# A graph attention layer on one core: queries ahead of scores and rectifiers on ScalarE, head sums and clip ahead of quotient and last sum on VectorE

## The chip, the cores and the metric

The kernel runs on one core of a Trainium2 chip. The metric is the time of one execution on the device, in microseconds (us). The engines are TensorE (PE, its weight loads PEld), VectorE (DVE), ScalarE (ACT), GpSimd (POOL) and SyncE (SP). Each runs its own instructions in the order written and waits at semaphores for the others.

## The reference

There are 50,000 nodes with 96 features, 25,000 edges sorted by target node, 8 heads of 12 features.

```python
h = jnp.maximum(_layernorm(x, axis=-1), 0.0)
Q_h, K_h, V_h = h @ Wq + bq, h @ Wk + bk, h @ Wv + bv      # (N, 8, 12)
E = edge_attr @ We + be
score = K_h[src] * Q_h[dst] / sqrt(12) * E
score = exp(clip(score.sum(-1, keepdims=True), -5.0, 5.0))
wV = segment_sum(V_h[src] * score, dst)
Z = segment_sum(score, dst)
out = x + wV / (Z + 1e-06)
```

## The kernel before

Edges come in tiles of 128, two tiles at a time (a tile pair, j = 0 to 97): tile j of the first half and tile j of the second half of the list. For each pair these stages follow one another:

- GpSimd (L302) gathers the rows of both end nodes by index, four gather instructions per pair, up to 14 pairs ahead.
- VectorE takes their moments (L472, stats). Once per two pairs it combines them (L480 to L489, up to dvar); ScalarE makes the spread (L312, L315) and VectorE refines it in small Newton steps (L495 to L513, nwt, rstd, nmr).
- ScalarE normalizes and rectifies (L324, hb), four instructions per pair.
- TensorE turns node and edge rows (L377), ScalarE copies the result (L333, tT), TensorE projects keys, values, queries and edge features (L386).
- ScalarE copies the queries (L339, qs). VectorE multiplies keys and queries (L519, kq), then the edge features (L524, kqe), sums within each head (L529, ssum) and clips (L536, clip). ScalarE takes the exponential (L344, into msgs), VectorE multiplies the values with it (L540, msgs).
- VectorE builds the mask that says which of 384 nodes an edge's target is (L549, hot, and L551, carry). TensorE sums messages and scores per node with it (L407, L410); the last pair has its own sums (L403).
- ScalarE reads the sums of the scores (L349, zeps), VectorE takes the reciprocal (L559, zinv), multiplies (L563, the quotient, written back to the accumulators) and adds x (L570, xw). SyncE stores the rows.

The stages of different pairs are interleaved. Each engine has a loop over i, written by hand, that calls every stage for a pair at a fixed distance from i. In VectorE's `work(i)` the products, head sums and clip are for pair i, the messages for i - 1, reciprocal, quotient and last sum for i - 2, the moments for i + 5. `group(stage, i + n)` calls a stage only where i + n is even, so with `group(newton1, i + 3)` the Newton steps are in odd i, and the combination of the moments is in even i. "Odd pair" and "even pair" below mean i.

Two semaphores tie consecutive pairs together. The accumulators are one set only: `sums(j)` on TensorE waits until xw of pair j - 1 is done (`rows_ok`), and zeps of pair j waits for `sums(j)` (`acc_ok`). The queries are held twice. The exponential for pair i (`scores`) waits for the clip of pair i.

Of the kernel before, what the change touches and what calls it, by code (L numbers as in the profile page):

```python
# [5 lines left out]
def gnn_edge_attention(nc, x, src, dst, edge_attr, wq, bq, wk, bk, we, be, wv, bv, out):  # L6
# [39 lines left out]
    with ctx:  # L46
# [76 lines left out]
        def ps_p(b, lo, hi):  # L123
            return ps[:, 2 + 2 * b:4 + 2 * b, lo:hi]
# [62 lines left out]
        def need(eng, s, value):  # L187
            if value > 0:
                eng.wait_ge(s, value)

        def at(stage, j):
            if 0 <= j < PR:
                stage(j)

        def group(stage, j):

            if 0 <= j < PR and j % 2 == 0:
                stage(j // 2)
# [108 lines left out]
        @block.scalar  # L307
        def _(act):
            def spread(g):
                b = g % 2  # L310
                act.wait_ge(stat_ok, g + 1)
                nc.scalar.activation(lnv[:, b, :], dvar[:, b, :], ACT.Ln, bias=eps[:, :],  # L312
                                     scale=1.0 / D).then_inc(ln_ok, 1)
                act.wait_ge(ln_ok, g + 1)
                nc.scalar.activation(rst0[:, b, :], lnv[:, b, :], ACT.Exp, scale=-0.5).then_inc(rst0_ok, 1)  # L315

            def relu(j, half):
                b = j // 2 % 2
                if half == 0:
                    act.wait_ge(norm_ok, j // 2 + 1)  # L320
                    need(act, turned, j - 1)
                for k in range(2):
                    n = 4 * (j % 2) + 2 * half + k
                    last = nc.scalar.activation(hb[:, j % 2, 2 * half + k, :], (xs, xd)[half][:, j % RING, k, :],  # L324
                                                ACT.Relu, bias=nmr[:, b, n:n + 1], scale=rstd[:, b, n:n + 1])
                if half == 1:
                    last.then_inc(h_ok, 1)

            def turn(j):
                b = j % 2  # L330
                act.wait_ge(turned, j + 1)
                need(act, proj_ok, j - 1)
                nc.scalar.activation(tT[0:D, b, :, :], ps[0:D, 0:2, 0:3 * P], ACT.Copy).then_inc(t_ok, 1)  # L333

            def queries(j):
                b = j % 2
                act.wait_ge(proj_ok, j + 1)
                need(act, kq_ok, j - 1)
                nc.scalar.activation(qs[:, b, :, :], ps_p(b, 2 * D, 3 * D), ACT.Copy,  # L339
                                     scale=float(HD) ** -0.5).then_inc(q_ok, 1)  # L340

            def scores(j):
                act.wait_ge(clip_ok, j + 1)
                nc.scalar.activation(msgs[:, 2 * j:2 * j + 2, D:C], clip[:, j % 2, :, :], ACT.Exp).then_inc(exp_ok, 1)  # L344

            def z_up(j):
                act.wait_ge(acc_ok, j + 1)
                need(act, zinv_ok, j)
                nc.scalar.activation(zeps[:, :, :], acc[:, :, D:C], ACT.Copy, bias=1e-6).then_inc(zeps_ok, 1)  # L349

            for j, k in ((0, 0), (1, 0), (1, 1)):
                for side, a in enumerate((src, dst)):
                    lo = (k * PR + j) * P
                    act.dma_start(idx0[:, side, k, j:j + 1], a[lo:lo + P].unsqueeze(1)).then_inc(idx0_in[j], 16)
            nc.scalar.preload_act_table_set("natural_log_exp_and_others")
            act.wait_ge(blank, 2)
            for i in range(-4, PR + 2):
                at(z_up, i - 2)
                at(turn, i + 2)
                at(scores, i)  # L360
                at(lambda j: relu(j, 0), i + 3)
                at(lambda j: relu(j, 1), i + 3)
                at(queries, i + 1)
                group(spread, i + 4)

        @block.tensor
# [84 lines left out]
        def _(dve):  # L451
# [14 lines left out]
            def moments(j, half):  # L466
                b = j // 2 % 2
                if half == 0:
                    dve.wait_ge(gathered[j % RING], (j // RING + 1) * 64)
                part = (xs, xd)[half]  # L470
                for k in range(2):
                    last = V.bn_stats(stats[:, b, 4 * (j % 2) + 2 * half + k, :], part[:, j % RING, k, :])  # L472
                if half == 1:
                    last.then_inc(stat_s, 1)
# [68 lines left out]
            def onehots(j, k):  # L543
                b = j % 2
                if j == PR - 1:
                    return
                if k == 0:
                    need(dve, acc_ok, j - 1)
                V.tensor_scalar(hot[:, b, k, :], woff[:, :], drel[:, 2 * j + k:2 * j + k + 1], None, ALU.is_equal)  # L549
                if k == 1:  # L550
                    V.tensor_copy(carry[:, b, :, 0], tail[:, 2 * j:2 * j + 2]).then_inc(onehot_ok, 1)  # L551
# [20 lines left out]
            def work(i):  # L572
                at(times_q, i)
                at(messages, i - 1)
                group(newton0, i + 3)
                at(z_inverse, i - 2)
                at(times_e, i)
                group(newton1, i + 3)
                at(means, i - 2)
                at(head_sums, i)  # L580
                group(newton2, i + 3)
                at(finish, i - 2)
                at(clips, i)
                group(shifts, i + 3)
                at(lambda j: onehots(j, 0), i)
                at(lambda j: onehots(j, 1), i)
                at(lambda j: moments(j, 0), i + 5)
                at(lambda j: moments(j, 1), i + 5)
                group(halves, i + 4)
                group(spreads, i + 4)  # L590
# [69 lines left out]
            for i in range(-5, 0):  # L660
                work(i)
                if i == -5:
                    dve.wait_ge(viol_sum, 1)
                    V.tensor_copy(bad[:, :], ps[:, 7, 0:1]).then_inc(prep, 1)
            for i in range(PR + 2):
                work(i)
                if 1 <= i < 7:
                    last = last_onehot(i - 1)
                    if i == 6:
                        last.then_inc(last_ok, 1)  # L670
# [55 lines left out]
```

## Time and profile before

| | us |
|---|---|
| runs, median (lowest to highest) | 545.92 (545.73 to 546.61) |
| profiled execution, its own time | 545.05 |
| its span | 543.1 |
| VectorE busy | 478.9 (88%) |
| TensorE busy | 447.2 (82%) |
| GpSimd busy | 376.9 (69%) |
| ScalarE busy | 302.8 (56%) |

In the 40 slices of the span VectorE is at nine tenths or more from the fifth to near the end, and TensorE's granted clock is at its upper level until the last two slices. The chain of work that ended last names GpSimd for 58% and time between its instructions for 22%. Such a chain is followed back from the end; where an engine never waits, it stays on it, whether or not anyone waits for that engine. The list of waits says who does.

### The profile page before, as it was taken

Reading aid. Unit: us, or ns where it says so; the run is one execution under the profiler, and the core shown is the slowest. Engines: PE = TensorE matmul, PEld = TensorE weight load, DVE = VectorE, ACT = ScalarE, POOL = GpSimd, SP = SyncE. Lnnn points to the kernel's source line nnn. Section 1 sums busy time; section 2 is a strip of 40 time slices with the busy share of each in tenths; the row PEclk is TensorE's granted clock in tenths of the full one; section 3 lists DMA queues with packets and bytes.
Section 4 is the critical chain, followed back from the end, with each engine's and each line's share of the span. In section 5 each row is a group of like instructions: output and inputs, shape, how many; then the busy total and the mean of one; then the engine's idle time right before and its main releaser. Section 6 shows DMA issues by size and latency. Waiting matters only on the chain.

```text
span 543.1 us, 12498 instructions
## 1 busy us (share of the span) xinstructions
PE 447.2 (82%) x3356; PEld 412.2 (76%) x3356; DVE 478.9 (88%) x1965; ACT 302.8 (56%) x883; POOL 376.9 (69%) x403
## 2 busy tenths in 40 slices
PE   1279888888898888888889889888888888988865
PEld 0278787787887887878878878778878878878855
DVE  6468999999999999999999999999999999999862
ACT  0364566565566566656656656655655655666510
POOL 6777777777777777777777777777777777775000
PEclk9999999999999999999999999999999999999986
DMA  4733765756657557575575665755757557555311
GB/s 102 183 76 103 200 161 157 201 161 186 173 160 210 158 164 202 163 203 161 160 200 162 183 179 161 210 155 155 218 156 205 150 162 209 161 158 154 99 66 43
DMA packets 96583, 87.86 MB, mean 162 GB/s; under 512 B 39676, under 2 KB 90242, under 8 KB 96514
## 3 DMA queue, kind: packets, MB, share of 16 engines
q1 hardware_dynamic: 83106, 67.78, 42.9%
q0 software_dynamic: 12544, 19.29, 14.9%
q8 instruction: 27, 0.44, 0.4%
q14 instruction: 42, 0.34, 0.2%
q10 hardware_dynamic: 864, 0.00, 0.1%
HBM read 58.12 MB, written 28.90 MB: 160 GB/s over the span
## 4 chain that ended last, share of the span: by engine, by line
POOL 58%; issue 22%; DVE 12%; ACT 4%; PE 3%; DMA 1%; SPq 0%; ACTq 0%
POOL xs L302 29%; POOL xd L302 29%; DVE xw L570 3%; ACT hb L324 2%; DVE zinv L559 2%; DVE ssum L529 1%; PE ps L403 1%; DVE stats L472 1%; PE ps L407 1%; DVE hot L549 1%; DMA xd<-in_x_dram,idx 1%; DVE kqe L524 1%; DVE kq L519 1%; DVE ps L563 1%; ACT lnv L312 1%
## 5 line engine op out<-in xcount | busy, mean ns | idle before, releaser
L407 PE MATMUL ps<-msgs,hot 128*128 128x104 f32 x1164 | 184.2, 282 | 60.5 <-DVE xw L570 60.5
L302 POOL DMA_INDIRECT xs<-in_x_dram,idx x196 | 188.6, 962 | 60.7 <-issue 59.4
L302 POOL DMA_INDIRECT xd<-in_x_dram,idx x196 | 186.6, 952 | 59.7 <-issue 59.7
L407 PEld LDWEIGHTS ps<-msgs,hot 128*128 128x128 f32 x1164 | 154.4, 193 | 73.3 <-issue 73.3
L386 PEld LDWEIGHTS ps<-w_all,tT 97*128 97x128 f32 x1176 | 163.1, 195 | 24.0 <-issue 24.0
L386 PE MATMUL ps<-w_all,tT 97*128 97x96 f32 (+1 forms) x1176 | 176.0, 301 | 4.1 <-DVE msgs L540 2.3
L344 ACT ACTIVATE msgs<-clip 128x16 f32<-128x16 f32 x98 | 21.2, 216 | 146.6 <-DVE clip L536 146.6
L333 ACT ACTIVATE tT<-ps 96x768 f32<-96x768 f32 x98 | 79.0, 806 | 25.6 <-PE ps L377 25.2
L377 PE MATMUL ps<-ident,hb 128*96 128x128 f32 x392 | 72.5, 281 | 9.3 <-ACT hb L324 9.3
L324 ACT ACTIVATE hb<-xs,nmr,rstd 128x96 f32<-128x96 f32 x196 | 79.4, 452 | 1.0 <-DVE nmr L513 0.8
L324 ACT ACTIVATE hb<-xd,nmr,rstd 128x96 f32<-128x96 f32 x196 | 79.4, 452 | 0.0
L410 PE MATMUL ps<-msgs,carry 128*128 128x104 f32 x384 | 74.5, 276 | 0.0
L563 DVE TENSOR_TENSOR ps<-ps,zinv 128x576 f32<-128x576 f32 x98 | 73.9, 754 | 0.1
L570 DVE TENSOR_TENSOR xw<-ps,xw 128x576 f32<-128x576 f32 x98 | 73.3, 748 | 0.1
L549 DVE TENSOR_SCALAR hot<-woff,drel 128x384 f32<-128x384 f32 x194 | 72.7, 416 | 0.0
L410 PEld LDWEIGHTS ps<-msgs,carry 128*128 128x128 f32 x384 | 58.6, 193 | 0.0
L559 DVE RECIPROCAL zinv<-zeps 128x48 f32<-128x48 f32 x98 | 43.5, 444 | 13.7 <-ACT zeps L349 13.7
L377 PEld LDWEIGHTS ps<-ident,hb 128*96 128x96 f32 x392 | 47.5, 135 | 10.3 <-ACT hb L324 5.3
L377 PE MATMUL ps<-ident,ea 128*96 128x128 f32 x196 | 54.9, 280 | 0.0
L519 DVE TENSOR_TENSOR kq<-ps,qs 128x192 f32<-128x192 f32 x98 | 34.7, 354 | 22.5 <-ACT qs L339 21.8
L472 DVE BATCH_NORM_STATS2 stats<-xs 128x6 f32<-128x96 f32 x196 | 40.1, 245 | 11.7 <-DMA xd<-in_x_dram,idx 11.7
L472 DVE BATCH_NORM_STATS2 stats<-xd 128x6 f32<-128x96 f32 x196 | 39.1, 239 | 0.0
(86 smaller groups left out, 341.8 us busy)
## 6 DMA issues: line engine op xcount, KB each, us to landing
xw<-in_x_dram SPq DMA_DIRECT2D x196, 144.0 KB
out_dram<-xw SPq DMA_DIRECT2D x196, 144.0 KB
ea<-in_edge_attr_dram SPq DMA_DIRECT2D x27, 336.0 KB
xs<-in_x_dram,idx POOLq DMA_INDIRECT x196
xd<-in_x_dram,idx POOLq DMA_INDIRECT x196
ea<-in_edge_attr_dram SPq DMA_DIRECT2D x1, 288.0 KB
erow<-in_src_dram SPq DMA_DIRECT2D x1, 49.0 KB
erow<-in_dst_dram SPq DMA_DIRECT2D x1, 49.0 KB
```

The source lines that it names most:

```text
L302: nc.gpsimd.indirect_dma_start(into[:, j % RING, k, :], None, x[:, :], bass.IndirectOffsetOnAxis(ap=which, axis=0),).then_inc(gathered[j % ...
L324: last = nc.scalar.activation(hb[:, j % 2, 2 * half + k, :], (xs, xd)[half][:, j % RING, k, :], ACT.Relu, bias=nmr[:, b, n:n + 1], scale=r ...
L333: nc.scalar.activation(tT[0:D, b, :, :], ps[0:D, 0:2, 0:3 * P], ACT.Copy).then_inc(t_ok, 1)
L377: last = nc.tensor.transpose(ps[0:D, k, part * P:(part + 1) * P], what, ident[:, :])
L386: last = nc.tensor.matmul(ps[:, 2 + 2 * b + k, lo:hi], tT[:, b, k, part * P:(part + 1) * P], w_all[:, lo:hi], start=True, stop=True)
L407: last = nc.tensor.matmul(to, hot[:, b, k, s * P:(s + 1) * P], msgs[:, 2 * j + k, :], start=True, stop=not goes_on)
L410: last = nc.tensor.matmul(to, carry[:, b, k, :], msgs[:, 2 * j - 2 + k, :], start=False, stop=True)
L472: last = V.bn_stats(stats[:, b, 4 * (j % 2) + 2 * half + k, :], part[:, j % RING, k, :])
L549: V.tensor_scalar(hot[:, b, k, :], woff[:, :], drel[:, 2 * j + k:2 * j + k + 1], None, ALU.is_equal)
L559: V.reciprocal(zinv[:, :, :], zeps[:, :, :]).then_inc(zinv_ok, 1)
L563: V.tensor_tensor(by_head(acc[:, :, 0:D]), by_head(acc[:, :, 0:D]), wide(zinv[:, :, :]), ALU.mult).then_inc(mean_ok, 1)
L570: V.tensor_tensor(slot, acc[:, :, 0:D], slot, ALU.add).then_inc(rows_ok, 1)
```

## The change

On ScalarE the copy of the queries of pair i + 1 is called ahead of the exponential of pair i and the rectifiers of pair i + 3, and no longer behind them. On VectorE the head sums of pair i stand ahead of the quotient of pair i - 2, and the clip of pair i ahead of the last sum of pair i - 2. The Newton steps keep their place in the text, so `newton2` now stands ahead of the quotient and `shifts` (nmr) ahead of the last sum. The instructions themselves are the same.

```diff
                 at(turn, i + 2)
+                at(queries, i + 1)
                 at(scores, i)
                 at(lambda j: relu(j, 0), i + 3)
                 at(lambda j: relu(j, 1), i + 3)
-                at(queries, i + 1)
                 group(spread, i + 4)
...
                 at(times_e, i)
                 group(newton1, i + 3)
-                at(means, i - 2)
                 at(head_sums, i)
                 group(newton2, i + 3)
-                at(finish, i - 2)
+                at(means, i - 2)
                 at(clips, i)
                 group(shifts, i + 3)
+                at(finish, i - 2)
```

VectorE, an even pair in the steady part of the loop, as a difference; ps<-ps,zinv is the quotient, xw the last sum:

```order
 L559 RECIPROCAL zinv<-zeps 128x48 [waits zeps_ok]
 L524 TENSOR_TENSOR kqe<-ps,kq 128x192 [waits kq_ok]
-L563 TENSOR_TENSOR ps<-ps,zinv 128x6x96 [waits zinv_ok]
-L529 TENSOR_REDUCE ssum<-kqe 128x16 [waits kqe_ok]
+L529 TENSOR_REDUCE ssum<-kqe 128x16 [waits kqe_ok]
+L563 TENSOR_TENSOR ps<-ps,zinv 128x6x96 [waits zinv_ok]
+L536 TENSOR_SCALAR clip<-ssum 128x16 [waits sum_ok]
 L570 TENSOR_TENSOR xw<-ps,xw 128x576 [waits xw_in6,mean_ok]
-L536 TENSOR_SCALAR clip<-ssum 128x16 [waits sum_ok]
```

The head sums now follow the instruction that makes their input, and the clip stands between quotient and last sum.

VectorE, an odd pair, with the Newton steps in it:

```order
-L563 TENSOR_TENSOR ps<-ps,zinv 128x6x96 [waits zinv_ok]
-L529 TENSOR_REDUCE ssum<-kqe 128x16 [waits kqe_ok]
-L507 SCALAR_TENSOR_TENSOR rstd<-nwt,rst 128x8 [waits nw1]
+L529 TENSOR_REDUCE ssum<-kqe 128x16 [waits kqe_ok]
+L507 SCALAR_TENSOR_TENSOR rstd<-nwt,rst 128x8 [waits nw1]
+L563 TENSOR_TENSOR ps<-ps,zinv 128x6x96 [waits zinv_ok]
+L536 TENSOR_SCALAR clip<-ssum 128x16 [waits sum_ok]
+L513 SCALAR_TENSOR_TENSOR nmr<-msum,rstd 128x8 [waits rstd_ok]
 L570 TENSOR_TENSOR xw<-ps,xw 128x576 [waits xw_in5,mean_ok]
-L536 TENSOR_SCALAR clip<-ssum 128x16 [waits sum_ok]
-L513 SCALAR_TENSOR_TENSOR nmr<-msum,rstd 128x8 [waits rstd_ok]
```

Clip and nmr, which stood behind the last sum, are ahead of it.

ScalarE, one pair in the steady part, before:

```order
L333 ACTIVATE tT<-ps 96x768 [waits proj_ok,turned]
L344 ACTIVATE msgs<-clip 128x2x8 [waits clip_ok]
L324 ACTIVATE hb<-xs,nmr,rstd 128x96 [waits turned,norm_ok]
L324 ACTIVATE hb<-xs,nmr,rstd 128x96
L324 ACTIVATE hb<-xd,nmr,rstd 128x96 x2
L339 ACTIVATE qs<-ps 128x192 [waits kq_ok,proj_ok]
```

and with the change:

```order
L333 ACTIVATE tT<-ps 96x768 [waits proj_ok,turned]
L339 ACTIVATE qs<-ps 128x192 [waits kq_ok,proj_ok]
L344 ACTIVATE msgs<-clip 128x2x8 [waits clip_ok]
L324 ACTIVATE hb<-xs,nmr,rstd 128x96 [waits turned,norm_ok]
L324 ACTIVATE hb<-xs,nmr,rstd 128x96
L324 ACTIVATE hb<-xd,nmr,rstd 128x96 x2
```

The copy of the queries moved from behind the rectifiers to the place ahead of the exponential.

## Rows read from the trace of the kernel before

**Rows 1.** The waits: who waited for whom, us in total, times, longest.
```profile
PE ps L407 <- DVE xw L570: 60.5, 95, 2.7
...
DVE kq L519 <- ACT qs L339: 21.8, 45, 1.2
...
DVE zinv L559 <- ACT zeps L349: 13.7, 5, 7.5
DVE stats L472 <- DMA xd<-in_x_dram,idx: 11.7, 7, 5.2
```

**Rows 2.** Timeline of VectorE, work of an odd tile pair: start us, us, operation.
```profile
302.54 0.44 DVE L559 RECIPROCAL zinv<-zeps 128x48 f32<-128x48 f32 x1
...
303.19 0.75 DVE L563 TENSOR_TENSOR ps<-ps,zinv 128x576 f32<-128x576 f32 x1
303.86 0.34 DVE L529 TENSOR_REDUCE ssum<-kqe 128x16 f32<-128x192 f32 x1
...
304.19 0.75 DVE L570 TENSOR_TENSOR xw<-ps,xw 128x576 f32<-128x576 f32 x1
...
304.93 0.19 DVE L513 SCALAR_TENSOR_TENSOR nmr<-msum,rstd 128x8 f32<-128x8 f32 x1
305.04 0.74 DVE L549 TENSOR_SCALAR hot<-woff,drel 128x384 f32<-128x384 f32 x2
```

**Rows 3.** Timeline of VectorE, the even pair that follows, up to the next quotient.
```profile
306.94 0.36 DVE L519 TENSOR_TENSOR kq<-ps,qs 128x192 f32<-128x192 f32 x1 [0.45 <-ACT qs L339]
...
307.48 0.44 DVE L559 RECIPROCAL zinv<-zeps 128x48 f32<-128x48 f32 x1
307.84 0.30 DVE L524 TENSOR_TENSOR kqe<-ps,kq 128x192 f32<-128x192 f32 x1
308.05 0.75 DVE L563 TENSOR_TENSOR ps<-ps,zinv 128x576 f32<-128x576 f32 x1
308.71 0.34 DVE L529 TENSOR_REDUCE ssum<-kqe 128x16 f32<-128x192 f32 x1
308.98 0.75 DVE L570 TENSOR_TENSOR xw<-ps,xw 128x576 f32<-128x576 f32 x1
309.64 0.17 DVE L536 TENSOR_SCALAR clip<-ssum 128x16 f32<-128x16 f32 x1
309.71 0.74 DVE L549 TENSOR_SCALAR hot<-woff,drel 128x384 f32<-128x384 f32 x2
...
311.73 0.17 DVE L489 SCALAR_TENSOR_TENSOR dvar<-mdif,m 128x8 f32<-128x8 f32 x1
...
312.62 0.44 DVE L559 RECIPROCAL zinv<-zeps 128x48 f32<-128x48 f32 x1
```

**Rows 4.** Timeline of all engines near the end, where no gathers are left.
```profile
518.27 0.45 DVE L559 RECIPROCAL zinv<-zeps 128x48 f32<-128x48 f32 x1 [1.10 <-ACT zeps L349]
...
519.77 0.75 DVE L570 TENSOR_TENSOR xw<-ps,xw 128x576 f32<-128x576 f32 x1
...
520.66 0.44 PE L407 MATMUL ps<-msgs,hot 128*128 128x104 f32 x2 [1.14 <-DVE xw L570]
...
522.70 0.21 ACT L349 ACTIVATE zeps<-ps 128x48 f32<-128x48 f32 x1 [1.64 <-PE ps L407]
522.94 0.45 DVE L559 RECIPROCAL zinv<-zeps 128x48 f32<-128x48 f32 x1 [1.09 <-ACT zeps L349]
```

**Rows 5.** Timeline of VectorE, first pair: neighbours that need each other's result.
```profile
32.48 0.36 DVE L524 TENSOR_TENSOR kqe<-ps,kq 128x192 f32<-128x192 f32 x1
32.87 0.35 DVE L529 TENSOR_REDUCE ssum<-kqe 128x16 f32<-128x192 f32 x1
```

**Rows 6.** Timeline of GpSimd: gather instructions, a long one early, two plain ones.
```profile
48.65 1.14 POOL L302 DMA_INDIRECT xd<-in_x_dram,idx  x1 [0.30 <-issue]
...
303.67 0.95 POOL L302 DMA_INDIRECT xd<-in_x_dram,idx  x1 [0.30 <-issue]
304.92 0.98 POOL L302 DMA_INDIRECT xs<-in_x_dram,idx  x1 [0.30 <-issue]
```

## The prediction

> **What bounds the kernel now.** I read three views: who waited for whom, the timeline of VectorE over one round of two tile pairs, and the timeline of all engines at the end.
>
> The waits name two short stalls that recur [rows 1]. VectorE stands 45 times ahead of the product with the queries (kq), 21.8 us in all, and TensorE stands 95 times ahead of the segment sums, for VectorE's last sum (xw), 60.5 us. VectorE waits for the quotient's input only 5 times, and for a gather 7 times. So gathers arrive in time nearly always.
>
> The work repeats every two tile pairs, since the layer-norm steps run once per two. I measure a round from one reciprocal (zinv) to the same one two pairs later: 302.54 to 312.62, 10.08 us [rows 2, 3]. It has four legs:
> - A, odd pair, zinv to the end of xw: 304.19 + 0.75 - 302.54 = 2.40 us [rows 2].
> - B, from there to the even pair's zinv: 307.48 - 304.94 = 2.54 us; the 0.45 us wait for the queries lies in it [rows 2, 3].
> - C, even pair, zinv to the end of xw: 308.98 + 0.75 - 307.48 = 2.25 us [rows 3].
> - D, from there to the odd zinv: 312.62 - 309.73 = 2.89 us [rows 3]. VectorE works without a visible gap up to dvar, and ScalarE makes the spread from that.
>
> The reader should also see a loop through three engines. The sums of tile pair j need the accumulators that xw of pair j-1 has freed, and zinv of pair j needs those sums. Near the end it runs with nothing else in its way [rows 4]: xw ends at 519.77 + 0.75 = 520.52, TensorE starts at 520.66, ScalarE takes the denominators at 522.70, and zinv starts at 522.94. From xw to zinv that is 2.42 us, whatever VectorE does meanwhile. In leg B this path has 2.54 - 2.42 = 0.12 us of slack. The kq wait hides it: almost as soon as that wait goes, the loop is late.
>
> **The change, part by part.** No instruction is added or removed. What counts is which ones stand between zinv and xw, because all of them lie in the loop.
>
> 1. ScalarE takes the queries first. TensorE makes their projection ahead of the sums, and at the sums it stands idle until xw is done [rows 1]; so the projection is over by then, about when the clip now comes, and the queries run in time in which ScalarE waited. VectorE's 0.45 us at kq goes, because by my account the queries no longer stand behind the rectifiers. Alone this is worth at most the 0.12 us of slack per round, since leg B is then the loop.
>
> 2. In leg B clip and nmr no longer follow xw. They took 0.07 us (309.64 to 309.71, clip) and 0.11 us (304.93 to 305.04, nmr) of VectorE's queue [rows 2, 3]. VectorE alone would need 2.54 - 0.45 - 0.18 = 1.91 us. The loop needs 2.42, so leg B is 2.42, a gain of 0.12, and VectorE waits 0.51 us at zinv in place of 0.45 at kq.
>
> 3. Leg C gets longer. The head sums now follow kqe at once and need its result. Where two such neighbours stand with nothing between, the second starts 0.03 us after the first has ended (32.48 + 0.36 = 32.84, next at 32.87) [rows 5]; neighbours with nothing to wait for overlap (kqe at 307.84 lasts 0.30, the next starts at 308.05, 0.09 before its end) [rows 3]. So the even pair runs: kqe ends at zinv + 0.66; head sums at 0.69; means 0.27 later (308.71 to 308.98), at 0.96; clip at 0.96 + 0.66 = 1.62; xw would start at 1.69, but needs the quotient, which ends at 0.96 + 0.75 = 1.71, so 1.74; its end is 2.49. Before it was 2.25: +0.24 us.
>
> 4. Leg A gets longer too. Head sums at 0.69 (one small Newton step fills most of the gap after kqe); the step to the next large instruction is 0.33 us (303.86 to 304.19, with a Newton step in it), so means is at 1.02; clip 0.67 later (303.19 to 303.86), at 1.69; nmr at 1.76; xw at 1.87, ending at 2.62 [rows 2]. Before 2.40: +0.22 us.
>
> 5. Leg D loses the clip that stood behind xw, 0.07 us: 2.89 to 2.82.
>
> The round: 2.62 + 2.42 + 2.49 + 2.82 = 10.35 us against 10.08, +0.27 us. There are 98 tile pairs, so 49 rounds; the first pairs still wait for gathers [rows 1] and the last one has its own ending, so I count 47: 47 x 0.27 = 12.7 us. From the profiled execution's 545.05 us this gives 557.7. The median of the runs before is 0.87 above that execution, so I forecast 558.6 us.
>
> The bound on the stalls in 3 and 4. In the sum they cost about 0.12 + 0.05 us in C and 0.04 in A, 0.21 per round. At the least they cost nothing, which leaves +0.06 per round; at most each hand-over costs twice, +0.48. I take the value of rows 5, which show the same two instructions as neighbours.
>
> Here a page speaks against the row. In rows 5 the second instruction starts 0.39 us after the first, against 0.21 for kqe and an unrelated successor in rows 3. The Trainium skill, "VectorE: DVE Perf Modes", section on the DRAIN, says that a semaphore between chained VectorE instructions costs nothing extra, since the pipe is emptied after each anyway. By that rule the sum would be 47 x 0.06 = 2.8 us instead of 12.7. The overlapped starts in rows 3 speak for the row.
>
> **The rivals.**
> - The stalls cost nothing: +0.06 per round, 545.92 + 2.8 = 548.7 us. For it: two products of this size are in flight anyway. Against it: rows 5.
> - Faster, because the loop does not bind. If sums and denominators came less than 1.91 us after xw, leg B would be VectorE's own, and the round 10.08 - 0.45 + 0.21 = 9.84. Then the gather stream decides: a gather instruction every 1.25 us (303.67 to 304.92) [rows 6], eight in a round, 10.00 us. 47 x 0.08 = 3.8 us less: 542.1 us. It decides from the point at which TensorE's sums take under some 1.5 us. Against it: 2.42 us in rows 4, on a TensorE that had waited 1.14 us and was free to start.
> - An even trade: the wait moves from kq to zinv at the same length (0.45 against 0.51), and fewer small instructions end up in the loop than I think: 546 us.
> - Much slower, because hot, clip and the gathers meet in another phase. A gather instruction takes 0.95 us, but 1.14 where it met a mask instruction [rows 6], 0.19 more. GpSimd has time for that; if VectorE paid the like once per pair where it is on the loop, hence twice a round less what it pays now, I put 0.2 us per round on top: 47 x 0.47 = 22.1, 568.0 us. Nothing in the rows says that the new order meets them more often.
>
> The rows show the gathers stretched by 0.19 us. The Trainium skill, "SBUF — State Buffer", section "Who interferes with whom", has an exclusive lock there, with the later one blocked for the whole instruction. With it each meeting would cost up to one whole mask instruction on one of the two, which is the last rival; the 0.19 us agrees with a part of one.
>
> **How the numbers follow.** Forecast 0.72; stalls free 0.05; even trade 0.05; loop not binding 0.08; contention 0.10. The forecast's own range: half the stalls is 47 x 0.105 = 5 us less, 0.1 us of contention per round 5 us more, so 553.6 to 563.6. Stretched halfway to the rivals on both sides it is 552 to 567, which leaves out about 2 in 10. A measurement of this kernel tells a difference of about 0.2% from none, 1.1 us. Faster by more than that: 0.08; within it: 0.05; slower: 0.72 + 0.05 + 0.10 = 0.87.
>
> **What would show each step.** Right: the kq wait is gone from the list, and in its place VectorE waits some 47 times at zinv for the denominators, 0.5 us each, only in even pairs; zinv to zinv over two pairs is 10.35 us; in the timeline the head sums start 0.03 us after kqe's end; the waits of clip's exponential on ScalarE shrink, and that brings nothing. Near the end, without gathers, the loop that was 4.67 us (518.27 to 522.94) [rows 4] is 2.49 + 2.42 = 4.91. Wrong: if kq still waits, ScalarE's move is not what I think; if zinv shows no wait, the loop does not bind; if VectorE waits for gathers throughout, the stream has become the bound.

## The result, and the profile after

| | us |
|---|---|
| changed kernel, median of 4 runs (lowest to highest) | 560.44 (559.17 to 561.21) |
| before, on the same chips | 545.83 (541.87 to 546.61) |
| ratio, 95% interval | 1.027 (1.0233 to 1.0306) |
| profiled execution | 559.17, span 557.4 |

The kernel is slower by 2.7%, 14.6 us. The forecast was 558.6 us, the range 552 to 567.

The waits of the changed kernel:

```profile
PE ps L407 <- DVE xw L570: 87.6, 95, 2.9
ACT qs L339 <- PE ps L386: 78.3, 92, 2.1
...
DVE zinv L559 <- ACT zeps L349: 37.6, 47, 6.4
...
DVE stats L472 <- DMA xd<-in_x_dram,idx: 10.0, 4, 5.5
```

The wait for the queries at kq, 45 times in [rows 1], is no longer in the list. In its place VectorE waits 47 times at the reciprocal (zinv) for the denominators, 37.6 us in all where it was 13.7; in the steady part these are waits of 0.51 to 0.54 us, in even pairs only. TensorE's wait for the last sum (xw) has grown from 60.5 to 87.6 us. ScalarE now waits for the projection of the queries, 78.3 us, with nobody behind it in the steady part.

VectorE in the changed kernel, an odd pair and the even pair behind it, up to the next quotient; it answers to [rows 2, 3]:

```profile
301.41 0.45 DVE L559 RECIPROCAL zinv<-zeps 128x48 f32<-128x48 f32 x1
301.78 0.29 DVE L524 TENSOR_TENSOR kqe<-ps,kq 128x192 f32<-128x192 f32 x1
...
302.11 0.35 DVE L529 TENSOR_REDUCE ssum<-kqe 128x16 f32<-128x192 f32 x1
...
302.46 0.75 DVE L563 TENSOR_TENSOR ps<-ps,zinv 128x576 f32<-128x576 f32 x1
303.12 0.16 DVE L536 TENSOR_SCALAR clip<-ssum 128x16 f32<-128x16 f32 x1
303.20 0.15 DVE L513 SCALAR_TENSOR_TENSOR nmr<-msum,rstd 128x8 f32<-128x8 f32 x1
303.28 0.74 DVE L570 TENSOR_TENSOR xw<-ps,xw 128x576 f32<-128x576 f32 x1
...
306.45 0.45 DVE L559 RECIPROCAL zinv<-zeps 128x48 f32<-128x48 f32 x1 [0.51 <-ACT zeps L349]
306.82 0.29 DVE L524 TENSOR_TENSOR kqe<-ps,kq 128x192 f32<-128x192 f32 x1
307.15 0.35 DVE L529 TENSOR_REDUCE ssum<-kqe 128x16 f32<-128x192 f32 x1
307.42 0.76 DVE L563 TENSOR_TENSOR ps<-ps,zinv 128x576 f32<-128x576 f32 x1
308.08 0.18 DVE L536 TENSOR_SCALAR clip<-ssum 128x16 f32<-128x16 f32 x1
308.20 0.76 DVE L570 TENSOR_TENSOR xw<-ps,xw 128x576 f32<-128x576 f32 x1
...
310.90 0.17 DVE L489 SCALAR_TENSOR_TENSOR dvar<-mdif,m 128x8 f32<-128x8 f32 x1
...
311.77 0.45 DVE L559 RECIPROCAL zinv<-zeps 128x48 f32<-128x48 f32 x1
```

The legs are: A, 301.41 to 303.28 + 0.74 = 304.02, 2.61 us; B, to 306.45, 2.43; C, to 308.20 + 0.76 = 308.96, 2.51; D, to 311.77, 2.81. Together 10.36 us, against 10.08 before. In the even pair the head sums start at 307.15, 0.04 us after kqe has ended (306.82 + 0.29).

The end, where no gathers are left; it answers to [rows 4]:

```profile
528.70 0.45 DVE L559 RECIPROCAL zinv<-zeps 128x48 f32<-128x48 f32 x1 [1.17 <-ACT zeps L349]
...
530.46 0.76 DVE L570 TENSOR_TENSOR xw<-ps,xw 128x576 f32<-128x576 f32 x1
...
531.37 0.44 PE L407 MATMUL ps<-msgs,hot 128*128 128x104 f32 x2 [0.77 <-DVE xw L570]
...
533.41 0.21 ACT L349 ACTIVATE zeps<-ps 128x48 f32<-128x48 f32 x1 [2.34 <-PE ps L407]
533.65 0.45 DVE L559 RECIPROCAL zinv<-zeps 128x48 f32<-128x48 f32 x1 [1.17 <-ACT zeps L349]
```

From one zinv to the next it is 4.95 us, where it was 4.67. From the end of xw (531.22) to zinv it is 2.43 us, before 2.42. All that was added lies between zinv and xw.

### The profile page after: what moved, and what is told of

It reads as the page before. It is cut to its first block, busy times and chain, and to the rows that moved or that the text cites. A ratio compares the mean times of both kernels' runs of the same rounds, so it can differ in the third digit from the quotient of the medians.

```text
span 557.4 us, 12498 instructions
## 1 busy us (share of the span) xinstructions
PE 435.3 (78%) x3356; PEld 412.1 (74%) x3356; DVE 487.7 (87%) x1965; ACT 303.0 (54%) x883; POOL 375.4 (67%) x403
## 4 chain that ended last, share of the span: by engine, by line
DVE 56%; PE 20%; issue 13%; ACT 7%; POOL 3%; DMA 1%; SPq 0%
PE ps L407 13%; DVE xw L570 12%; DVE zinv L559 7%; DVE hot L549 6%; DVE stats L472 6%; DVE ssum L529 6%; DVE kqe L524 4%; PE ps L410 4%; DVE clip L536 3%; ACT lnv L312 2%; ACT zeps L349 2%; ACT rst L315 2%; DVE dvar L489 1%; DVE mdif L480 1%; DVE ps L563 1%
## 5 line engine op out<-in xcount | busy, mean ns | idle before, releaser
L407 PE MATMUL ps<-msgs,hot 128*128 128x104 f32 x1164 | 184.9, 282 | 87.6 <-DVE xw L570 87.6
L302 POOL DMA_INDIRECT xs<-in_x_dram,idx x196 | 186.3, 950 | 60.6 <-issue 58.2
L386 PE MATMUL ps<-w_all,tT 97*128 97x96 f32 (+1 forms) x1176 | 173.0, 298 | 0.7 <-DVE msgs L540 0.5
L559 DVE RECIPROCAL zinv<-zeps 128x48 f32<-128x48 f32 x98 | 44.4, 453 | 39.7 <-ACT zeps L349 37.6
L339 ACT ACTIVATE qs<-ps 128x192 f32<-128x192 f32 x98 | 32.3, 330 | 82.0 <-PE ps L386 78.3
L549 DVE TENSOR_SCALAR hot<-woff,drel 128x384 f32<-128x384 f32 x194 | 74.4, 424 | 0.0
L349 ACT ACTIVATE zeps<-ps 128x48 f32<-128x48 f32 x98 | 19.8, 202 | 73.0 <-PE ps L407 64.8
L312 ACT ACTIVATE lnv<-dvar,eps 128x8 f32<-128x8 f32 x49 | 14.7, 301 | 54.9 <-DVE dvar L489 54.9
```

What stands on the lines that cost most here:

```text
L302: nc.gpsimd.indirect_dma_start(into[:, j % RING, k, :], None, x[:, :], bass.IndirectOffsetOnAxis(ap=which, axis=0),).then_inc(gathered[j % ...
L386: last = nc.tensor.matmul(ps[:, 2 + 2 * b + k, lo:hi], tT[:, b, k, part * P:(part + 1) * P], w_all[:, lo:hi], start=True, stop=True)
L407: last = nc.tensor.matmul(to, hot[:, b, k, s * P:(s + 1) * P], msgs[:, 2 * j + k, :], start=True, stop=not goes_on)
L559: V.reciprocal(zinv[:, :, :], zeps[:, :, :]).then_inc(zinv_ok, 1)
```

## The experiments

The legs below are medians over 26 rounds in the steady part (tile pairs 20 to 71), each taken from the timeline as above. "Time" is the median of the runs. A few rounds in which TensorE's granted clock was halved are a good microsecond longer; they move the time and not the medians. The mean of the 26 rounds is 10.35 us in the changed kernel, but 10.41 with VectorE's part alone and with the head sums put back, 10.43 with clip and nmr put back, 10.22 without carried sums and 10.14 with the product up.

| kernel | A | B | C | D | round | time | ratio to before (95%) |
|---|---|---|---|---|---|---|---|
| before | 2.39 | 2.55 | 2.24 | 2.89 | 10.07 | 545.8 | |
| changed | 2.61 | 2.43 | 2.52 | 2.78 | 10.34 | 560.4 | 1.027 (1.0233 to 1.0306) |
| ScalarE's part alone | 2.41 | 2.43 | 2.25 | 2.97 | 10.06 | 544.5 | 0.9973 (0.9949 to 0.9996) |
| VectorE's part alone | 2.61 | 2.43 | 2.52 | 2.79 | 10.35 | 559.1 | 1.0238 (1.0191 to 1.0285) |
| clip and nmr put back | 2.60 | 2.43 | 2.52 | 2.80 | 10.35 | 561.0 | 1.0294 (1.0255 to 1.0334) |
| head sums put back | 2.61 | 2.43 | 2.45 | 2.86 | 10.36 | 561.7 | 1.032 (1.0272 to 1.0367) |
| carry copy ahead of the head sums | 2.63 | 2.43 | 2.52 | 2.78 | 10.36 | 560.6 | 1.0289 (1.0265 to 1.0313) |
| mask in the loop | 2.94 | 2.43 | 2.88 | 2.43 | 10.67 | 577.0 | 1.0564 (1.0511 to 1.0616) |
| no carried sums | 2.61 | 1.98 | 2.52 | 2.79 | 10.00 | 551.3 | 1.0119 (1.0072 to 1.0167) |
| product and head sums up | 2.05 | 2.65 | 2.04 | 3.37 | 10.12 | 547.1 | 1.0022 (0.9998 to 1.0046) |
| the same, three gathers | 2.05 | 2.46 | 2.04 | 3.37 | 9.93 | 541.1 | 0.9926 (0.9893 to 0.9958) |
| product up | 2.23 | 2.43 | 2.17 | 3.21 | 10.07 | 549.8 | 1.0102 (1.0082 to 1.0122) |
| ScalarE's part, three gathers | 2.40 | 2.43 | 2.25 | 2.82 | 9.90 | 540.1 | 0.9921 (0.99 to 0.9943) |

### The two halves of the change

ScalarE's part alone:

```diff
                 at(turn, i + 2)
+                at(queries, i + 1)
                 at(scores, i)
                 at(lambda j: relu(j, 0), i + 3)
                 at(lambda j: relu(j, 1), i + 3)
-                at(queries, i + 1)
```

> ScalarE's part alone: the queries ahead of exponential and rectifiers, VectorE in the order of before. Theory (the loop xw - sums - zeps - zinv binds): VectorE's 0.45 us wait at kq goes, leg B can only fall to the loop's 2.42 us, so at most 0.12 us less per round of two tile pairs, 47 rounds, 5.6 us: about 540 us; VectorE now waits at zinv in even pairs, some 0.3 us; gathers may hold it a little above that, 540 to 545 us. Rival (the moved queries are what costs, because ScalarE now stands at the projection ahead of exponential and rectifiers): this kernel has the whole loss, about 560 us, and VectorE's part alone none.

It took 544.5 us, 0.27% less than before. Leg B fell from 2.55 to 2.43 us, as the loop allows. But leg D grew by 0.08 us, and the round stayed at 10.06. VectorE's timeline, around an even pair:

```profile
307.50 0.45 DVE L559 RECIPROCAL zinv<-zeps 128x48 f32<-128x48 f32 x1 [0.38 <-ACT zeps L349]
...
309.74 0.91 DVE L549 TENSOR_SCALAR hot<-woff,drel 128x384 f32<-128x384 f32 x2
310.57 0.15 DVE L551 COPY carry<-tail 128x2 f32<-128x2 f32 x1
```

VectorE waits 0.38 us at zinv, as expected. The two mask instructions take 0.91 us together, against 0.74 in [rows 3], and only the first of the instructions that combine the moments (mdif, L480) is shorter, 0.17 us for 0.24. The difference, 0.10 us, is where the gain went; two later runs test what lengthens the masks.

VectorE's part alone (the second half of the diff, ScalarE as before):

> VectorE's part alone: head sums ahead of the quotient, clip and nmr ahead of the last sum, ScalarE in the order of before. Theory: legs A and C are as in the changed kernel (2.62 and 2.51 us), and leg B is the loop's 2.42 us with or without the queries' move, since the clip comes 0.7 us earlier and takes the rectifiers and the queries along; so 10.36 us per round and the whole loss, 558 to 561 us, perhaps 1.6 us less at the start, where ScalarE in the changed kernel stood at the first projections. Rival (queries cost): about 546 us.

It took 559.1 us, with all four legs as in the changed kernel. So VectorE's part has the whole loss, and the queries are not its cause. Nor is their move needed to end the wait at kq: the list of waits of this kernel no longer has it either. The first zinv comes at 44.13 us, at 45.89 in the changed kernel. That the queries' move costs this difference at the start is not shown: in the traces of the ten other kernels with the same move the first zinv lies anywhere from 44.26 to 46.55 us. One of them (44.68) has the changed kernel's instructions up to that point.

### The two moves on VectorE, one at a time

```diff
                 group(newton2, i + 3)
                 at(means, i - 2)
+                at(finish, i - 2)
                 at(clips, i)
                 group(shifts, i + 3)
-                at(finish, i - 2)
```

> The changed kernel with clip and nmr put back behind the last sum; the head sums stay ahead of the quotient, right behind the instruction that makes their input. Theory (neighbours that need each other's result cost, whatever stands there): even pair, quotient at zinv + 0.96, last sum waits for it until 1.74, ends at 2.49; odd pair, quotient at 1.02, last sum at 1.80, ends at 2.55; leg D 2.89; leg B 2.42; round 10.35 us, as in the changed kernel, so 559 to 561 us. Rival (only the instructions moved into the loop count): clip and nmr are out again, 0.07 in C and 0.18 in A less, 0.07 more in D: 10.18 us per round, about 552 us.

It came out at 561.0 us and 10.35 us per round: taking clip and nmr out of the loop brought nothing. VectorE, an even pair:

```profile
306.52 0.29 DVE L524 TENSOR_TENSOR kqe<-ps,kq 128x192 f32<-128x192 f32 x1
306.85 0.35 DVE L529 TENSOR_REDUCE ssum<-kqe 128x16 f32<-128x192 f32 x1
307.12 0.76 DVE L563 TENSOR_TENSOR ps<-ps,zinv 128x576 f32<-128x576 f32 x1
307.91 0.76 DVE L570 TENSOR_TENSOR xw<-ps,xw 128x576 f32<-128x576 f32 x1
```

The last sum starts at 307.91, 0.03 us after the quotient it needs has ended (307.12 + 0.76). Before, the head sums filled that gap. The hand-over costs as much as clip did. In the odd pair too the last sum starts 0.79 us after the quotient, where with clip and nmr between them it was 0.82.

```diff
                 group(newton1, i + 3)
+                at(means, i - 2)
                 at(head_sums, i)
                 group(newton2, i + 3)
-                at(means, i - 2)
                 at(clips, i)
```

> The changed kernel with the head sums put back between quotient and last sum; clip and nmr stay ahead of the last sum. Theory: kqe no longer has its reader next to it, but the clip has the head sums next to it in even pairs: last sum at zinv + 1.67, end at 2.42 (before 2.25); odd pair: head sums 1.32, Newton step 1.58, clip 1.69, nmr 1.76, last sum 1.87, end at 2.62; legs B 2.42 and D 2.82: 10.28 us per round, 0.08 less than the changed kernel, 47 rounds, 3.8 us: about 556.5 us. Rival (the head sums' early place is the whole cost): about 546 us.

It took 561.7 us, 5 us more than expected, and the round is 10.36 for 10.28. Legs A and C came out within 0.03 us (2.61 and 2.45); leg D is 2.86 for 2.82. In the even pair shown, the mask instructions took 0.90 us for 0.74:

```profile
305.48 0.45 DVE L559 RECIPROCAL zinv<-zeps 128x48 f32<-128x48 f32 x1 [0.49 <-ACT zeps L349]
...
307.10 0.22 DVE L536 TENSOR_SCALAR clip<-ssum 128x16 f32<-128x16 f32 x1
307.19 0.75 DVE L570 TENSOR_TENSOR xw<-ps,xw 128x576 f32<-128x576 f32 x1
307.86 0.90 DVE L549 TENSOR_SCALAR hot<-woff,drel 128x384 f32<-128x384 f32 x2
```

Each move alone thus costs as much as both. The losses do not add up, since clip can stand in the gap that the quotient leaves and a hand-over can lie beside another.

### Does the place decide, or the amount of work?

One mask instruction moved into the loop, nothing added:

```diff
                 at(clips, i)
                 group(shifts, i + 3)
+                at(lambda j: onehots(j, 0), i)
                 at(finish, i - 2)
-                at(lambda j: onehots(j, 0), i)
                 at(lambda j: onehots(j, 1), i)
```

> The changed kernel with one of the two mask instructions of each pair (0.33 us of VectorE's queue) moved from behind the last sum to between clip and last sum; no work is added. Theory (the loop): legs A and C grow by 0.33 and by 0.28 us (in C the 0.05 us stall of the last sum is covered), leg D shrinks by 0.33, leg B stays at the loop's 2.42: 0.28 us more per round, 47 rounds, 13 us: about 573 us. Rival (VectorE is full, and only the sum of its work and stalls counts): no change, or 2 us less, 558 to 560 us.

577.0 us, 4 us more than expected. Legs A and C grew by 0.33 and 0.36 us and D shrank by 0.35, B did not move: 10.67 us. The same work in the same number of instructions costs 16.5 us more. VectorE is not simply full; where it works decides, between zinv and xw or behind xw.

TensorE's side of the loop, shortened:

```diff
-                        goes_on = s == 0 and j > 0
+                        goes_on = False
```

> The changed kernel without the sums that carry messages over from the pair before (4 of the 16 matmul passes of each pair's sums on TensorE), so rows at the seams lack a part. VectorE and ScalarE are as in the changed kernel. Theory (leg B is TensorE's sums and their hand-overs): the sums take some 0.45 us less, leg B falls from 2.42 to about 1.95 us, leg D stays since VectorE and the spread set it; the round falls by 0.45 to about 9.9, and is then held by the gathers at 10.0 to 10.06: 545 us or a little less. Rival (VectorE's own stalls cost the time, TensorE is beside the point): 559 to 560 us.

The round fell from 10.34 to 10.00 us, B from 2.43 to 1.98, with VectorE's legs A, C and D unchanged. So the loop through TensorE is what leg B waits for. The time fell by 9 us only, to 551.3, 6 us more than I wrote. The mean round is 10.22 us: five of the 26 rounds are 11.2 to 11.4 us long, with sums at half the clock in them. The list of cores shows the lower granted clock of this execution (0.990 in the changed kernel):

```profile
core 0: 548.8 us, clock 0.946
```

Product and head sums ahead of the reciprocal:

```diff
-                at(z_inverse, i - 2)
                 at(times_e, i)
                 group(newton1, i + 3)
                 at(head_sums, i)
+                at(z_inverse, i - 2)
```

> The changed kernel with the product with the edge features and the head sums ahead of the reciprocal, so that neither stands in the loop; order: kq, messages, product, head sums, reciprocal, quotient, clip, last sum. Theory (what stands between zinv and the end of xw decides): leg C falls from 2.51 to about 2.0 us, leg A from 2.62 to about 2.07, VectorE no longer waits at zinv, and the round would be VectorE's own, 9.9 to 9.97 us. As in the kernel with ScalarE's part alone, the gather stream then holds VectorE at 10.0 to 10.06 per round: 541 to 545 us. Rival (the neighbours that wait for each other cost, and there are as many as before): 10.3 us per round, 558 us.

Legs A and C fell to 2.05 and 2.04 us, and the round to 10.12, 547.1 us. The loss is nearly gone with head sums and clip still ahead of quotient and last sum; what counts is how long it is from the reciprocal to the end of the last sum. It is not faster than before, 1.0022 (0.9998 to 1.0046), and 2 us slower than I expected.

### What holds the shorter orders at 10.1

> The kernel with product and head sums ahead of the reciprocal, but from the ninth pair on one of the four gathers of each pair is replaced by a plain load of consecutive rows on SyncE's queue, so that pair's target rows are not the right ones. GpSimd then issues three gather instructions per pair, 3.75 us, and has time to spare. Theory (the gather stream holds VectorE at 10.0 to 10.06 us per round, by meetings at the mask instructions or by late gathers): the round falls to VectorE's own 9.9 to 9.97 us, 2 to 5 us less than with four gathers. Rival (10.06 is VectorE's own pace and that gathers have the same is chance): no difference.

The edit, on top of the order just shown:

```diff
                     for side, into in ((0, xs), (1, xd)):
+                        if k == 1 and side == 1 and j >= 8:
+                            continue
...
+            def plain(j):
+                need(sp, h_ok, j - RING + 1)
+                sp.dma_start(xd[:, j % RING, 1, :], x[j * P:(j + 1) * P, :]).then_inc(plain_in[j % RING], 16)
```

541.1 us, 6 us less than with four gathers. From the third to the fourteenth the rounds take 10.1 us, as with four gathers, though from the ninth pair on there are only three to a pair and the plain loads run. Then GpSimd has filled its ring and waits, and all rounds take 9.93. VectorE with four gathers:

```profile
301.03 0.35 DVE L536 TENSOR_SCALAR clip<-ssum 128x16 f32<-128x16 f32 x1
301.16 0.76 DVE L570 TENSOR_TENSOR xw<-ps,xw 128x576 f32<-128x576 f32 x1
301.83 0.74 DVE L549 TENSOR_SCALAR hot<-woff,drel 128x384 f32<-128x384 f32 x2
...
307.27 0.93 DVE L549 TENSOR_SCALAR hot<-woff,drel 128x384 f32<-128x384 f32 x2
```

and with three, GpSimd standing at the ring:

```profile
300.19 0.16 DVE L547 TENSOR_SCALAR clip<-ssum 128x16 f32<-128x16 f32 x1
...
300.32 0.76 DVE L581 TENSOR_TENSOR xw<-ps,xw 128x576 f32<-128x576 f32 x1
...
300.99 0.74 DVE L560 TENSOR_SCALAR hot<-woff,drel 128x384 f32<-128x384 f32 x2
...
303.06 0.94 POOL L310 DMA_INDIRECT xs<-in_x_dram,idx  x1 [1.84 <-ACT hb L332]
...
306.42 0.74 DVE L560 TENSOR_SCALAR hot<-woff,drel 128x384 f32<-128x384 f32 x2
```

A pair of masks takes up to 0.93 us in the one and 0.74 in the other. That 0.19 us is the difference of the rounds, 10.12 to 9.93. The clip is longer too (0.35 for 0.16), but delays nothing: xw starts 0.13 us after it in both. The gather at 303.06 has waited 1.84 us for ScalarE, as the ring is full. The same edit on ScalarE's part alone:

> ScalarE's part of the change alone, and from the ninth pair on one of four gathers per pair replaced by a plain load of consecutive rows on SyncE's queue, so target rows are not the right ones. Theory (the 10.06 us of ScalarE's part alone is its own 9.96 us, 2.40 + 2.42 + 2.25 + 2.89, plus 0.1 us that gather instructions put on VectorE's mask instructions): once GpSimd has filled its ring and waits, the mask instructions take 0.74 us for two again and the round is 9.96 us; 3 to 4 us less in all. Rival (10.06 is its own pace): no difference.

540.1 us, and 9.90 us per round once GpSimd waits, against 10.06. Leg D fell from 2.97 to 2.82. So the gather instructions did take back what ScalarE's part had gained.

The product alone moved up, VectorE otherwise as before, ScalarE as in the change (`times_e` ahead of `z_inverse`):

> ScalarE's part of the change, VectorE in the order of before, but with the product with the edge features ahead of the reciprocal, so that it is done while VectorE waits for the denominators. Theory (only the quotient, the last sum and what stands between them and the reciprocal is in the loop): C 2.16, A 2.23, B 2.42, D 3.10, together 9.91 us, under the 10.0 us of the gather stream, which holds it at 10.0 to 10.12 by longer mask and clip instructions: 542 to 547 us. Rival (VectorE is not held by the gathers): 9.91 us, 538 us.

549.8 us, 1% slower than before and 3 us above my upper end. The legs A and C came out as written (2.23, 2.17). The rounds of the profiled execution, 546.1 us, are of 9.89 and 10.11 us, the latter with masks of 0.96 us; leg D is 3.21 for 3.10. Three rounds are 11.1 to 11.9 us long; in two of them the granted clock was halved, and in the third VectorE waited 1.10 us for a gather. The profiled execution was the fastest of seven; what the slower ones did was not seen, and part of the 1% stays open.

### The gap ahead of the head sums

```diff
                 group(newton1, i + 3)
+                at(carries, i)
                 at(head_sums, i)
```

(`carries` is the carry copy of `onehots`, taken out of it.)

> The changed kernel with the small carry copy (a step of 0.07 us on VectorE) moved from behind the mask instructions to between the product with the edge features (kqe) and the head sums, their reader. Theory (in even pairs the head sums stand 0.12 us idle for kqe, so a small instruction there is free): leg C stays at 2.51 us, leg A grows by some 0.03 to 2.65, leg D shrinks by 0.07 to 2.72, leg B stays 2.43; the round is 10.31 us, 0.04 less, 2 us less in all. Rival (hand-overs between neighbours cost nothing, each instruction only takes its own time): C and A grow by 0.07 each, D shrinks by 0.07, 10.42 us, 3 us more.

The time, 560.6 us, doesn't tell them apart: it is that of the changed kernel, between the 2 us less of the one and the 3 us more of the other. VectorE, the even pair:

```profile
305.25 0.46 DVE L564 RECIPROCAL zinv<-zeps 128x48 f32<-128x48 f32 x1 [0.49 <-ACT zeps L349]
305.62 0.30 DVE L524 TENSOR_TENSOR kqe<-ps,kq 128x192 f32<-128x192 f32 x1
305.83 0.16 DVE L556 COPY carry<-tail 128x2 f32<-128x2 f32 x1
305.95 0.35 DVE L529 TENSOR_REDUCE ssum<-kqe 128x16 f32<-128x192 f32 x1
...
307.01 0.76 DVE L575 TENSOR_TENSOR xw<-ps,xw 128x576 f32<-128x576 f32 x1
307.68 0.92 DVE L549 TENSOR_SCALAR hot<-woff,drel 128x384 f32<-128x384 f32 x2
```

The head sums start at zinv + 0.70 and xw ends at zinv + 2.52, with the copy as without. The copy was free there; the gap is real. Leg D did not shrink (2.78). In the pair shown the masks took 0.92 us, and they took over 0.8 us in 14 of the 26 even pairs.

## Why the prediction was right

**Result and mechanism.** The loop from xw through TensorE's sums and ScalarE's denominators back to zinv bound, as said. Its 2.42 us, read at the end of the trace of before, came back as 2.43, there and in eight of the test kernels. It fell only when TensorE's sums were cut (1.98).

**Step 1**, the queries: the kq wait went, and the part alone brought 0.27%. Leg B gained the 0.12 us; that the round would keep it was wrong, as VectorE's masks gave 0.1 us back. In the changed kernel this part brings nothing, and the reason given for the end of the kq wait is not needed there: with VectorE's part alone the wait is gone as well.

**Step 2**, B 2.42 us and the wait moved from kq to zinv: 2.43, and waits of 0.51 to 0.54 us.

**Steps 3 and 4**, the stalls and moves: C 2.51 for 2.49, A 2.61 for 2.62. The price of a hand-over taken from [rows 5] held: the measured starts are 0.03 to 0.04 us after the input's end, where unrelated neighbours overlap by 0.08. The rival with free stalls, 548.7 us, falls with that. The Trainium skill, "VectorE: DVE Perf Modes", section "The DRAIN you can't avoid", says of a chain of copies on VectorE that the semaphore costs nothing extra; the starts measured here do not agree with that for these instructions.

**Step 5**, D: 2.81 for 2.82 in the pair shown, but for a mixed reason. Over the steady part D lies a little lower, 2.78. The leg of before already held a longer instruction of another kind, the first that combines the moments: 0.24 us in 25 of the 26 rounds before, 0.17 in all of them with the change. Before:

```profile
311.21 0.24 DVE L480 TENSOR_TENSOR mdif<-stats 128x8 f32<-128x8 f32 x1
```

and with the change:

```profile
310.45 0.17 DVE L480 TENSOR_TENSOR mdif<-stats 128x8 f32<-128x8 f32 x1
```

The changed kernel has its own longer instructions, the masks, over 0.8 us in 13 of the 26 even pairs. The two nearly cancel, and that the forecast of D came out so close is luck.

**The sum.** 47 rounds of 0.27 us gave 12.7 us; the profiled executions differ by 14.1. Three things outside the sum make up the rest, and the prediction had none of them; that they come to no more than 2 us together is luck. The start took 1.6 us longer (first zinv 45.89 for 44.26), from a cause that stays open. At 64 to 68 us the granted clock fell, the sums took longer and VectorE waited 1.65 us at zinv; the time by stretch, with busy us of PE, PEld, DVE, ACT and POOL, then clock, DMA share and GB/s:

```profile
60.00:64.00 4.00, 3.60 (x29) 3.21 (x28) 3.93 (x21) 1.86 (x6) 3.09 (x4) 1.00 0.69 187
64.00:68.00 4.00, 3.31 (x17) 3.34 (x18) 2.79 (x11) 1.73 (x6) 3.08 (x4) 0.62 1.09 289
```

The end gave back 1.3 us: from the zinv of the third pair from the end to the end of the span it is 18.8 us, before 20.2, and the last sums took 5.97 us for 7.08, part of them at the upper clock (0.79 from 548 to 552 us, where before it was 0.50 from 532 to 536).

**The rivals.** The loop that does not bind, the even trade and the free stalls fell with the legs. The contention rival had its place right, the masks and the clip, but in the changed kernel it costs under 0.1 us a round, not 0.2 more. The range was said to be stretched halfway to the rivals on both sides; halfway is 551.2 and 565.8 us, not 552 and 567. The result lies inside either.

## What to carry to other kernels

When a short wait is next to go, look for the loop behind it that has little slack, and count what stands between its two ends on each engine; work that is moved there costs once per turn, even if the engine waits elsewhere. Read such a loop where the trace shows it alone, at the end of the kernel, and price a dependent neighbour by a place where two stand side by side. Independent work can be put into the gap in which the engine waits for the loop, here ahead of the reciprocal. That took 0.5 us out of each of the legs A and C, but the time did not fall below that of before, since VectorE's other work and the gathers then set the round. Two halves of a change need runs of their own.

## What the runs showed of the hardware

VectorE can be held to GpSimd's pace with no wait in the list. With ScalarE's part alone, both had rounds of 10.06 us for the whole steady part, and the mask instructions had grown from 0.74 to 0.91 us. With one gather of four taken off GpSimd, and once GpSimd stood at its full ring, the masks were back at 0.74 and the round at 9.90. The kernel before was already in such a state: there both have rounds of 10.07 us. The Trainium skill, "SBUF — State Buffer", section "Who interferes with whom", says that a VectorE instruction in a two-port mode, which `tensor_scalar` can enter, and one of GpSimd exclude each other at a shared pair of ports, the later one fully blocked. The rows agree that the one or the other is held, by 0.05 to 0.2 us, and that either can be: with ScalarE's part alone the masks, in the kernel before some gather instructions (0.98 for 0.94 us). That the masks run in that mode is shown by no run here. That the two settle into one phase is what the constant rounds show; which instruction comes first in it was not tested.

TensorE's granted clock fell to half, 1.2 of 2.4 GHz, between the first and the last rounds of several executions: once in the changed kernel, and most often in the one whose TensorE had the least work (mean 0.946, no carried sums). Leg B then took up to 3.29 us there for 1.98, and leg D up to 4.27 for 2.79, since the sums lie in the loop.
